# Wide tiles past TensorE in three heads of the last attention layer of a four-layer graph network

## The chip, the cores and the metric

The kernel runs on the 8 NeuronCores of one Trainium2 chip. Each core computes one graph of the batch (x[b], 1024 nodes by 128 features) and all cores run the same program; nothing passes between them. The metric is device microseconds of the slowest core. The kernel before takes 338.82 us, the median of three runs (338.6 to 340.09).

## What is computed

Four attention layers over one adjacency matrix (1024 x 1024, with self loops), each followed by a residual sum and a layer norm:

```
x = layernorm(x + L0(x)); x = layernorm(x + L1(x)); x = layernorm(x + L2(x)); x = layernorm(x + L3(x))
```

Only the last layer matters here, L3, with 4 heads of 32 features:

```
Wh = einsum('bnf,hfd->bhnd', x, W)
ei = einsum('bhnd,hd->bhn', Wh, a1);  ej = einsum('bhnd,hd->bhn', Wh, a2)
e = ei[:, :, :, None] + ej[:, :, None, :]
e = where(e > 0, e, 0.2 * e)
e = where(adj > 0, e, -9e15)
h = elu(softmax(e) @ Wh)
```

So a score is a leaky ReLU of a query term plus a key term, masked. No matrix product of queries and keys is needed; each head costs 1024 x 1024 elementwise scores, their exponential, and one product with the values.

## The kernel before, in words

**Tiles.** In the last layer ("layer 3" in the code) the scores of a head lie with keys on the partitions and queries along the row. A half tile is 128 keys (block j, 0 to 7) by 512 queries (half c, 0 or 1). A head has 16 half tiles, s % 16 = 8c + j, and the layer has 64 (heads 0 to 3 are steps s = 0 to 63). For a half tile:

- TensorE adds the mask into one of four PSUM banks (L1211, identity times mask_t) and subtracts the shift, a row over the queries that keeps the exponential in range (L1226, a matrix with one row of -1 times a row buffer). The mask product opens the bank, or adds to what ScalarE put there.
- The leaky part is done in one of two ways. Either ScalarE writes a ReLU of the query terms plus the key term into the bank beforehand (L800), and the exponential reads PSUM; or VectorE takes it after the scores (settle, L1743: max and add into arg) and the exponential reads SBUF. The table SETTLED says which tiles go by VectorE: five in head 0, six in heads 1 and 2 each, thirteen in head 3.
- ScalarE takes the exponential into prob (L813), a ring of 16 half tiles.
- TensorE weighs the values with it, two half tiles at a time (weigh_pair, L1257), five steps behind. After each half, the sums are copied out of PSUM (half_done, L1760), turned back (turn_back, L1268), and divided by their sums (half_scaled, L1770 to L1772).

**Order.** Each engine runs one loop over s in program order, written out by hand, with semaphores between the engines. On VectorE the steps of head n also carry the maxima for head n+1: eight maxima of 1024 keys for each block of queries (take_max, L1434, keys in SBUF plus adj_n), placed by MAX_NEXT, and the shift of each half (find_shift, L1444 to L1451), placed by FIND_NEXT. In head 0 the shifts of head 1 stand at steps 9 and 13, in heads 1 and 2 those of the next head at steps 5 and 12 of 16.

**Rows by DMA.** The terms of all heads (8 x 512 for each half, L660 and L661 on ScalarE) are stored to row_d in DRAM (L467). SP then spreads a row over all partitions: key terms (load_keys, L471, into two slots of qs) and query terms (load_rows, L477, into ks). The shift of head n (nshift, a column of 128 for each of eight blocks) is put into a row buffer of TensorE by four small DMAs for each half (place_shift, L483). SP's order for n = 1 to 3: shift half 0, shift half 1, rows of head n+1, and for n = 1 the keys of head 3.

**The way in.** After the norm of layer 2's result TensorE makes the key terms of both halves, VectorE takes eight maxima of half 0 and four of half 1 with the key terms in PSUM (L1434), with the sums of values (L1404) and the columns of key and query terms (L1392 to L1395) between them, then the first shift. TensorE waits for the second columns (cols L1395), opens the banks (L1207), turns the shift into a row (L962), makes the head rows of half 1 (L952), and begins the scores. The remaining four maxima of half 1 stand in VectorE's steps 0 to 3 (MAX_FIRST).

**The way out.** The last half is copied from PSUM (L1760), turned back, scaled (L1770 to L1775), added to x (L1474), and goes through the ELU (L687 on ScalarE, L1478), block statistics and variances (L1459, L1464), the root on ScalarE and the norm.

**GpSimd** makes the masks in layer 1 (adj_n L572, mask_t L575, the diagonal L578 to L587), eight small multiplications in head 0 of layer 3 (L592, from step 10 on) and two sums near the end (L597).

Of the kernel before, what the change touches and what calls it, by code (L numbers as in the profile page):

```python
# [20 lines left out]
P = 128  # L21
# [4 lines left out]
H = 4  # L26
# [42 lines left out]
MAX_FIRST = {0: 4, 1: 5, 2: 6, 3: 7}  # L69
# [30 lines left out]
def build(nc, t):  # L100
    with ExitStack() as ctx:
# [106 lines left out]

        shmx = sb("shmx", [P, 4])
# [5 lines left out]
        nshift = sb("nshift", [P, 2, BLOCKS])  # L215
# [8 lines left out]
        s_split = sem("s_split")  # L224
# [14 lines left out]
        s_at_again = sem("s_at_again")  # L239
# [70 lines left out]
        s_keys = [sem(f"s_keys{n}") for n in range(H)]  # L310
        s_si8 = [sem(f"s_si8{n}") for n in range(H)]
        s_place = [[sem(f"s_place{n}{c}") for c in range(2)] for n in range(H)]
# [16 lines left out]
        def bank_of(stage, c, what):  # L329
# [8 lines left out]
            if stage == 3:  # L338
                return {"xT": (6, 0), "keys": (7, 4), "si": (0, 6), "col": (2, 2), "v": (3, 5), "hrow": (6, 5),
                        "place": (3, 4)}[what][c]  # L340
# [50 lines left out]

        def by_act(layer, s):
            return s % TILES not in SETTLED[layer][s // TILES]

# [3 lines left out]
        def settled(layer, s):  # L398
            return s + 1 - bent(layer, s)
# [4 lines left out]
        def need_bank(eng, layer, s):  # L404

            e = s - RING
            if e >= 0 and by_act(layer, e):
                eng.wait_ge(s_exp[layer], e + 1)
            elif e >= 0:
                eng.wait_ge(s_settle[layer], settled(layer, e))  # L410
# [37 lines left out]
        def _(sp):  # L448
# [24 lines left out]
            def load_rows(n):  # L473

                need(sp, s_score[3], TILES * (n - 1))
                sp.wait_ge(s_stored[1], 16 * 2)
                sp.dma_start(si8[3][n], row_d[1, n:n + 1, :].to_broadcast([P, NODES])).then_inc(s_si8[n], 16)  # L477

            def place_shift(n, c):

                sp.wait_ge(s_shift[3], 2 * n + c + 1)
                for it in blocks(c):
# [25 lines left out]
        def _(pool):  # L508
# [57 lines left out]
            for j in range(BLOCKS):  # L566
                if j == RELOAD_AT:
                    pool.wait_ge(s_clip, 2 * QUADS)
                    for k in range(BLOCKS):
                        pool.dma_start(mask_t[:, k, :], t["adj_t"][k * P:(k + 1) * P, :]).then_inc(s_at_again, 16)  # L570
# [22 lines left out]
            pool.wait_ge(s_spare, BLOCKS)  # L593
            for c in range(2):
# [5 lines left out]
        def _(act):  # L600
# [189 lines left out]
            def heads(layer):  # L790
                total = TILES * HEADS[layer]

                def relu(s):
# [6 lines left out]
                    act.activation(ps[:, s % RING, :], si8[layer][n][:, cut(c)], ACT.Relu,  # L800
                                   bias=cols[layer][:, n, 3, j:j + 1]).then_inc(s_relu[layer], 1)

                def exps(s):
                    n, j, r = s // TILES, s % BLOCKS, s % DEEP
                    if by_act(layer, s):
                        act.wait_ge(s_score[layer], s + 1)
                        src, bias = ps[:, s % RING, :], cols[layer][:, n, 4, j:j + 1]
# [7 lines left out]
                for c in range(2):  # L815
                    act.wait_ge(s_ev["col"], ev("col", layer, c))
# [6 lines left out]
                if layer == 3:  # L823
                    heads_rows(1)
                act.wait_ge(s_open[layer], bent(layer, RING - 1))
                for s in range(total):
                    if layer == 2 and s == ELU3:
                        below_zero(3, 0)
                    exps(s)
                    r = s - 1 + RING  # L830
                    if r < total and by_act(layer, r):
                        relu(r)
# [19 lines left out]
            below_zero(4, 0)  # L852
            below_zero(4, 1)
# [8 lines left out]
        def _(pe):  # L862
# [329 lines left out]
            def heads(layer):  # L1192
                wide = F // HEADS[layer] + 1
                total, lag = TILES * HEADS[layer], LAGS[layer]

                for name in ("si", "v") + (("vsum",) if layer == 3 else ()):
                    pe.wait_ge(s_ev[name], ev(name, layer, 0))
                pe.wait_ge(s_ev["col"], ev("col", layer, 1))
                for bank in range(RING):
                    if bank == RING - 1:  # L1200
                        place_shift(layer, 0)
                        if layer == 3:
                            heads_rows(1)
                        pe.wait_ge(s_placed[layer], 1)

                    if by_act(layer, bank):
                        pe.matmul(ps[:, bank, :], ident_b[:, :], mask_t[:, 0, 0:HALF], start=True, stop=True,  # L1207
                                  skip_group_check=True).then_inc(s_open[layer], 1)

# [3 lines left out]
                def scores(s):  # L1213
                    n, tt = s // TILES, s % TILES
                    c, j, r = tt // BLOCKS, tt % BLOCKS, s % RING
# [22 lines left out]
                def weigh(s):  # L1238
# [5 lines left out]
                    for it in range(IB):  # L1244
                        acc = ps[:, 6 - 2 * c + it // 2, it % 2 * wide:(it % 2 + 1) * wide]
# [4 lines left out]
                def weigh_pair(s):  # L1250
# [4 lines left out]
                    pe.wait_ge(s_exp[3], s + 2)  # L1255
# [24 lines left out]
                for s in range(total + lag):  # L1280
                    if s < total:
# [49 lines left out]
        def _(dve):  # L1331
# [106 lines left out]
            def find_shift(layer, n, c):  # L1438
# [12 lines left out]
                dve.scalar_tensor_tensor(nshift[:, n % 2, at], best, SLOPE, shift[:, at], ALU.mult, ALU.max  # L1451
# [270 lines left out]
            def heads(layer):  # L1722
# [10 lines left out]
                def settle(s):  # L1733
# [3 lines left out]
                    elif s % TILES < RING:  # L1737
                        dve.wait_ge(s_si8[n], 16)
                    dve.wait_ge(s_score[layer], s + 1)

                    need(dve, s_exp[layer], max((e + 1 for e in range(s) if not by_act(layer, e)
# [142 lines left out]
```

## Time and profile before

| | us |
|---|---|
| median of three runs | 338.82 |
| the profiled execution | 338.75 |
| its span on the slowest core (core 7), first to last instruction | 337.0 |
| spans of the eight cores | 333.2 to 337.0 |
| last layer, first score to last weighing, core 7 | 239.5 to 323.6 |

The profile shows one execution on the slowest core. Times within it count from the first instruction. PE is TensorE's matmuls, PEld its weight loads, DVE is VectorE, ACT ScalarE, POOL GpSimd, SP the queue that issues most DMAs. L1743 is line 1743 of the kernel before.

### The profile page before, as it was taken

How to read it: one execution, taken by the hardware profiler on the slowest of the kernel's cores; microseconds unless marked ns; L12 is line 12 of the kernel's file. 1: busy time of each engine (PE TensorE's matmuls, PEld its weight loads, DVE VectorE, ACT ScalarE, POOL GpSimd, SP SyncE). 2: the span in 40 equal slices, each digit the busy share in tenths (PEclk: the TensorE clock that was granted, in tenths of full speed). 3: DMA queues.
4: the chain of work that ended last, by engine and by line, in shares of the span. 5: the costliest groups of instructions: out<-in, count | busy, mean ns of one | idle time of the engine just before them, and what ended most of it. 6: DMA issues, size and time to landing. Idle time of an engine off the chain costs nothing.

```text
span 337.0 us, 5901 instructions; the slowest of 8 cores (333.2 to 337.0 us)
## 1 busy us (share of the span) xinstructions
PE 276.4 (82%) x2063; PEld 148.3 (44%) x2063; DVE 264.4 (78%) x627; ACT 215.3 (64%) x354; POOL 126.3 (37%) x130
## 2 busy tenths in 40 slices
PE   3889999677298899997997799974988989899950
PEld 2432333114135677775765459942422333233320
DVE  3689999976978989999886481789359878886664
ACT  2478999573147878876853177541766787778623
POOL 2743564545699999998100010100006400001100
PEclk9979999799679999999999589998779999999995
DMA  5684564002407920000000000000070401000002
GB/s 115 82 141 103 81 92 65 0 2 61 127 0 93 196 58 2 3 2 0 2 2 3 0 0 3 0 1 6 12 179 1 125 2 45 19 2 0 1 0 62
DMA packets 12530, 14.23 MB, mean 42 GB/s; under 512 B 4979, under 2 KB 7539, under 8 KB 12502
## 3 DMA queue, kind: packets, MB, share of 16 engines
q0 software_dynamic: 3840, 7.08, 13.9%
q1 hardware_dynamic: 8230, 6.58, 7.6%
q8 instruction: 16, 0.26, 0.3%
q10 hardware_dynamic: 432, 0.21, 0.3%
q14 instruction: 12, 0.10, 0.2%
HBM read 17.19 MB, written 0.59 MB: 53 GB/s over the span
## 4 chain that ended last, share of the span: by engine, by line
PE 43%; DVE 18%; issue 11%; ACT 5%; DVEq 0%; ACTq 0%
PE ps L1115 7%; PE ps L1257 5%; PE ps L1105 4%; PE ps L1125 4%; PE ps L1246 4%; PE ps L1211 4%; PE ps L1226 3%; DVE vf L1434 3%; DVE arena L1640 2%; PE ps L962 2%; PE ps L1268 2%; DVE bns L1459 2%; DVE mask_n L1743 2%; PE ps L983 1%; ACT ps L800 1%
## 5 line engine op out<-in xcount | busy, mean ns | idle before, releaser
L813 ACT ACTIVATE arena<-mask_n,cols 128x512 f32<-128x512 f32 x38 | 27.3, 724 | 26.4 <-DVE mask_n L1743 26.3
L782 ACT ACTIVATE arena<-arena,shmx 128x1024 f32<-128x1024 f32 x32 | 36.8, 1150 | 5.9 <-DVE shmx L1640 5.0
L1640 DVE CUSTOM_DVE_ANT_0 arena<-ps,mask_n 128x1024 f32<-128x1024 f32 x32 | 38.9, 1216 | 0.2
L1562 DVE SCALAR_TENSOR_TENSOR arena<-ps,mask_t 128x1024 f32<-128x1024 f32 x32 | 37.5, 1214 | 1.4 <-PE ps L1002 1.2
L1211 PE MATMUL ps<-mask_t,ident_b 128*128 128x512 bf16 x80 | 31.7, 396 | 7.9 <-ACT ps L800 7.9
L715 ACT ACTIVATE arena<-arena 128x1024 f32<-128x1024 f32 x32 | 32.6, 1049 | 3.5 <-DVE arena L1562 3.1
L1257 PE MATMUL ps<-arena,v 128*33 128x512 f32 x128 | 34.2, 617 | 0.0
L1115 PE MATMUL ps<-ident,arena 128*128 128x128 f32 x256 | 33.7, 274 | 0.3 <-ACT arena L753 0.3
L1434 DVE CUSTOM_DVE_ANT_0 vf<-qs,adj_n 128x1024 bf16<-128x1024 f32 x24 | 29.1, 1224 | 4.1 <-DMA qs<-row_d 3.0
L1115 PEld LDWEIGHTS ps<-ident,arena 128*128 128x128 f32 x256 | 29.2, 140 | 5.8 <-issue 2.1
L572 POOL TENSOR_SCALAR adj_n<-adj_n 128x1024 bf16<-128x1024 bf16 x8 | 29.4, 3671 | 3.6 <-DVE mask_n L1581 3.0
L575 POOL TENSOR_SCALAR mask_t<-mask_t 128x1024 bf16<-128x1024 bf16 x8 | 29.0, 3627 | 0.6
L813 ACT ACTIVATE arena<-ps,cols 128x512 f32<-128x512 f32 x42 | 28.2, 677 | 0.2 <-PE ps L1226 0.2
L1226 PE MATMUL ps<-rowst,sel 128*128 128x512 f32 x48 | 27.6, 602 | 0.0
L1105 PE MATMUL ps<-ks,qs 96*128 96x512 f32 x64 | 23.9, 456 | 4.1 <-DVE shmx L1640 3.7
L1743 DVE SCALAR_TENSOR_TENSOR mask_n<-ks,cols,ps 128x512 f32<-128x512 f32 x25 | 18.3, 744 | 10.5 <-PE ps L1226 7.0
L549 POOL TENSOR_TENSOR cT<-cT,arena 128x512 f32<-128x512 f32 x13 | 16.7, 1281 | 25.7 <-DVE arena L1576 25.7
L1647 DVE COPY arena<-ps 128x512 f32<-128x512 f32 x32 | 22.0, 688 | 5.0 <-PE ps L1115 4.8
L1211 PEld LDWEIGHTS ps<-mask_t,ident_b 128*128 128x128 bf16 x80 | 8.3, 104 | 39.3 <-issue 16.0
L592 POOL TENSOR_SCALAR arena<-vtot,alone 128x128 f32<-128x128 f32 x8 | 8.8, 1114 | 41.2 <-ACT vtot L680 41.2
L753 ACT ACTIVATE arena<-ps 128x512 f32<-128x512 f32 x32 | 19.1, 597 | 7.9 <-PE ps L1115 7.6
L597 POOL TENSOR_TENSOR cT<-cT,arena 128x384 f32<-128x384 f32 x2 | 2.0, 1004 | 49.4 <-DVEq L1776 49.4
(183 smaller groups left out, 574.4 us busy)
## 6 DMA issues: line engine op xcount, KB each, us to landing
mask_t<-in_adj_t POOLq DMA_DIRECT2D x16, 256.0 KB, 9.0
adj_n<-in_adj_n POOLq DMA_DIRECT2D x8, 256.0 KB, 4.7
qs<-row_d SPq DMA_DIRECT2D x3, 512.0 KB, 6.4
ks<-row_d SPq DMA_DIRECT2D x3, 512.0 KB, 4.3
ks<-flat SPq DMA_DIRECT2D x12, 64.0 KB, 2.9
qs<-flat POOLq DMA_DIRECT2D x12, 64.0 KB, 2.7
qs<-flat SPq DMA_DIRECT2D x12, 64.0 KB, 5.6
x<-in_x SPq DMA_DIRECT2D x2, 256.0 KB, 5.6
```

The lines of the kernel that those rows point to most:

```text
L572: pool.tensor_scalar(adj_n[:, j, :], adj_n[:, j, :], 0.0, -BIG, ALU.is_le, ALU.mult).then_inc(s_mask3, 1)
L715: act.activation(prob0[:, n % 3, 2 * g:2 * g + 2, :], arg0[:, (2 * n + g) % 3, :, :], ACT.Exp, scale=2.0 * CLIP).then_inc(s_exp0, 1)
L782: act.activation(prob1[:, n % RING1, :], prob1[:, n % RING1, :], ACT.Exp, scale=-1.0, bias=shmx[:, n % 4:n % 4 + 1], accum_out=den[:, n:n ...
L813: act.activation(prob[:, r, :], src, ACT.Exp, bias=bias).then_inc(s_exp[layer], 1)
L1105: mm = pe.matmul(ps[:, 2 * (n % 2) + k, :], qs[0:3 * D, h, i * P:(i + 1) * P], ks[0:3 * D, h, cut(k)], start=True, stop=True)
L1115: mm = pe.transpose(ps[:, 4 + k, m * P:(m + 1) * P], prob1[:, n % RING1, j * P:(j + 1) * P], ident[:, :])
L1211: pe.matmul(bank, ident_b[:, :], mask_t[:, j, cut(c)], start=opens, stop=False, skip_group_check=True)
L1226: pe.matmul(ps[:, r, :], sel[:, :], rows_of[layer][n][:, cut(c)], start=False, stop=True, skip_group_check=True).then_inc(s_score[layer], 1)
L1257: pe.matmul(ps[ODD * k:ODD * k + W3, 6 + c, :], v3[:, n, j + k, :], prob[:, (s + k) % DEEP, :], start=j == 0, stop=j == BLOCKS - 2, skip_g ...
L1434: dve.tensor_tensor_reduce(junk[:, maxima[layer][0] % 2, 0:terms.shape[1]], terms, mask, 1.0, LOWEST, ALU.add, ALU.max, accum_out=to).then ...
L1562: dve.scalar_tensor_tensor(arg0[:, (2 * n + g) % 3, :, :], ps[:, at:at + 2, :], -0.5, mask_t[:, j, cut(c)].unsqueeze(1).to_broadcast([P, 2 ...
L1640: dve.tensor_tensor_reduce(prob1[:, n % RING1, :], pf[:, 2 * (n % 2) * HALF:(2 * (n % 2) + 2) * HALF], mask_n[:, i, :], 1.0, -LEAST, ALU.a ...
```

## The change

- Ten pairs of half tiles become wide tiles of 128 keys by 1024 queries: blocks 5, 6, 7 of head 1, blocks 4, 6, 7 of head 2, blocks 3, 5, 6, 7 of head 3. They don't go through TensorE's mask and shift products. GpSimd takes mask minus shift (minus, two buffers), VectorE the max and add (settle_wide, two buffers, at the step before), ScalarE one 1024-wide exponential at step 8c + j with c = 0; the step with c = 1 is skipped. The weighings stay as they are.
- For that the shift must lie on all partitions. After the eight places of a head's shift SP waits for them, stores the row to DRAM (shift_d), waits, and spreads it over all partitions into lowered (spread_shift), before it loads the next head's rows.
- SETTLED becomes (7, 9, 11, 13, 15), (14), (14), (1, 4, 9, 12); tile 14 of heads 1 and 2 is a wide one, so VectorE settles no half tile there. FIND_NEXT and MAX_NEXT stay.
- Four maxima of half 0 move from ahead of the first shift into VectorE's steps 0 and 1; the sum of values and the second columns move behind the first shift. TensorE opens two banks before the first shift, and the third and fourth behind the head rows.
- At the end ScalarE copies the last half from PSUM, and VectorE takes block statistics and variances of half 0 before the last scaling.
- GpSimd waits for each reloaded mask block by itself.

```diff
-THIRD = (1, 4, 6, 9, 12, 15)
-SETTLED = {2: (EVEN,), 3: ((7, 9, 11, 13, 15), THIRD, THIRD, (0, 1, 3, 4, 6, 7, 9, 10, 11, 12, 13, 14, 15))}
+WIDE = {1: (5, 6, 7), 2: (4, 6, 7), 3: (3, 5, 6, 7)}
+SETTLED = {2: (EVEN,), 3: ((7, 9, 11, 13, 15), (14,), (14,), (1, 4, 9, 12))}
...
-MAX_FIRST = {0: 4, 1: 5, 2: 6, 3: 7}
+MAX_FIRST = {2: {0: (4,), 1: (5,), 2: (6,), 3: (7,)}, 3: {0: (4, 5), 1: (6, 7)}}
...
+        shift_d = nc.dram_tensor("shift_d", (H, NODES), F32, kind="Internal").ap()
+        lowered = k0[:, :, :].bitcast(F32)
+        minus = [vf[1][:, :, :].rearrange("p t f -> p (t f)"), v2[:, :, :].rearrange("p t f -> p (t f)")[:, 0:NODES]]
...
             def place_shift(n, c):
                 sp.wait_ge(s_shift[3], 2 * n + c + 1)
+                if n >= 2:
+                    sp.wait_ge(s_score[3], place_of(3, TILES * (n - 1) - 1) + 1)
...
+            def spread_shift(n):
+                for c in range(2):
+                    sp.wait_ge(s_place[n][c], 16 * IB)
+                sp.dma_start(shift_d[n:n + 1, :], rows_of[3][n][0:1, :].bitcast(F32)).then_inc(s_kept, 16)
+                sp.wait_ge(s_kept, 16 * n)
+                need(sp, s_minus, sum(e < TILES * (n - 1) for e in wides))
+                sp.dma_start(lowered[:, n % 2, :], shift_d[n:n + 1, :].to_broadcast([P, NODES])).then_inc(s_lowered[n], 16)
...
             for n in range(1, H):
                 for c in range(2):
                     place_shift(n, c)
+                spread_shift(n)
                 if n + 1 < H:
                     load_rows(n + 1)
...
-            pool.wait_ge(s_at_again, 16 * BLOCKS)
             for j in range(BLOCKS):
+                pool.wait_ge(s_at[j], 16 * 2)
                 pool.tensor_scalar(mask_t[:, j, :], mask_t[:, j, :], 0.0, -BIG, ALU.is_le, ALU.mult).then_inc(s_mask2, 1)
...
+            def mask_less_shift(k):
+                n, j = wides[k] // TILES, wides[k] % BLOCKS
+                pool.wait_ge(s_lowered[n], 16)
+                need(pool, s_wide, k - 1)
+                pool.tensor_tensor(minus[k % 2], mask_t[:, j, :], lowered[:, n % 2, :], ALU.subtract).then_inc(s_minus, 1)
...
+                    if wide(layer, s):
+                        k = wides.index(s)
+                        act.wait_ge(s_wide, k + 1)
+                        need(act, s_av[layer], s + BLOCKS - DEEP + 1)
+                        act.activation(prob[:, r:r + BLOCKS + 1:BLOCKS, :],
+                                       first_si8[:, k % 2, :].rearrange("p (c n) -> p c n", n=HALF), ACT.Exp,
+                                       bias=cols[layer][:, n, 1, j:j + 1]).then_inc(s_exp[layer], 1)
+                        return
...
             below_zero(4, 0)
+            act.wait_ge(s_av[3], TILES * H)
+            act.activation(turnedc[0:FOLD, 1, :], ps[0:FOLD, 7, :], ACT.Copy).then_inc(s_accfree[3], 1)
             below_zero(4, 1)
...
+                    open_bank(0)
+                    open_bank(1)
+                    place_shift(3, 0)
+                    pe.wait_ge(s_ev["hrow"], ev("hrow", 3, 0))
+                    heads_rows(1)
+                    pe.wait_ge(s_ev["col"], ev("col", 3, 1))
+                    open_bank(2)
+                    pe.wait_ge(s_ev["v"], ev("v", 3, 0))
+                    pe.wait_ge(s_ev["vsum"], ev("vsum", 3, 0))
+                open_bank(3)
...
+                def settle_wide(k):
+                    n, j = wides[k] // TILES, wides[k] % BLOCKS
+                    dve.wait_ge(s_si8[n], 16)
+                    dve.wait_ge(s_minus, k + 1)
+                    if k == 0:
+                        dve.wait_ge(s_relu[3], bent(3, TILES - 1))
+                    elif k >= 2:
+                        dve.wait_ge(s_exp[3], exped(3, wides[k - 2]))
+                    dve.scalar_tensor_tensor(first_si8[:, k % 2, :], si8[3][n], cols[3][:, n, 2, j:j + 1], minus[k % 2],
+                                             ALU.max, ALU.add).then_inc(s_wide, 1)
...
                 for s in range(total + lag + 1):
-                    if s < total and not by_act(layer, s):
+                    if s < total and not by_act(layer, s) and not wide(layer, s):
                         settle(s)
+                    if layer == 3 and s + 1 in wides:
+                        settle_wide(wides.index(s + 1))
...
             columns(3, 0)
-            value_sums(0)
-
-            for k in range(1, BLOCKS):
+            for k in range(1, IB):
                 take_max(3, k, 0, 0)
             for k in range(IB):
                 take_max(3, k, 0, 1)
-                if k == 1:
-                    columns(3, 1)
             find_shift(3, 0, 0)
+            columns(3, 1)
+            value_sums(0)
             heads(3)
```

## Rows read from the trace of the kernel before

**Rows 1.** The page, part 1: span, busy time of the engines.

```profile
span 337.0 us, 5901 instructions; the slowest of 8 cores (333.2 to 337.0 us)
PE 276.4 (82%) x2063; PEld 148.3 (44%) x2063; DVE 264.4 (78%) x627; ACT 215.3 (64%) x354; POOL 126.3 (37%) x130
```

**Rows 2.** Windows, heads 1, 2, 3: stretch, length, busy by engine, PEclk, DMA share, GB/s.

```profile
262.00:281.00 19.00, 17.63 (x80) 6.05 (x79) 15.98 (x32) 14.76 (x25) 2.91 (x4) 1.00 0.21 56
281.00:301.00 20.00, 18.00 (x80) 6.24 (x80) 16.30 (x35) 15.83 (x26) 0.00 (x0) 1.00 0.10 27
301.60:319.60 18.00, 18.00 (x81) 6.28 (x80) 12.33 (x24) 12.54 (x20) 2.01 (x2) 1.00 0.02 1
```

**Rows 3.** Timeline of VectorE: second-half shifts of heads 1, 2 and 3.

```profile
261.84 0.16 DVE L1451 SCALAR_TENSOR_TENSOR nshift<-top,shift 128x4 f32<-128x4 f32 x1
281.51 0.16 DVE L1451 SCALAR_TENSOR_TENSOR nshift<-top,shift 128x4 f32<-128x4 f32 x1
301.78 0.16 DVE L1451 SCALAR_TENSOR_TENSOR nshift<-top,shift 128x4 f32<-128x4 f32 x1
```

**Rows 4.** Timeline of TensorE: two half tiles with their weighings, and the last weighings.

```profile
297.09 0.39 PE L1211 MATMUL ps<-mask_t,ident_b 128*128 128x512 bf16 x1
297.56 0.39 PE L1211 MATMUL ps<-mask_t,ident_b 128*128 128x512 bf16 x1
298.11 1.05 PE L1257 MATMUL ps<-arena,v 128*33 128x512 f32 x4
...
321.69 1.91 PE L1257 MATMUL ps<-arena,v 128*33 128x512 f32 x8
```

**Rows 5.** Groups by line (VectorE, ScalarE), then ScalarE's timeline at tiles 20 and 21.

```profile
L1743 DVE SCALAR_TENSOR_TENSOR mask_n<-ks,cols,ps 128x512 f32<-128x512 f32 x25 | 18.3, 744 | 10.5 <-PE ps L1226 7.0
L1562 DVE SCALAR_TENSOR_TENSOR arena<-ps,mask_t 128x1024 f32<-128x1024 f32 x32 | 37.5, 1214 | 1.4 <-PE ps L1002 1.2
L782 ACT ACTIVATE arena<-arena,shmx 128x1024 f32<-128x1024 f32 x32 | 36.8, 1150 | 5.9 <-DVE shmx L1640 5.0
...
269.76 0.72 ACT L813 ACTIVATE arena<-mask_n,cols 128x512 f32<-128x512 f32 x1 [1.41 <-DVE mask_n L1743]
271.00 0.67 ACT L813 ACTIVATE arena<-ps,cols 128x512 f32<-128x512 f32 x1
```

**Rows 6.** GpSimd: lines L582, L597, L549 (min/median/max ns); a page group; timeline.

```profile
L582 POOL TENSOR_TENSOR mask_t<-mask_t,anti x8: 416/422/427, 156.0 to 158.7; 128x128 bf16<-128x128 bf16 x8
L597 POOL TENSOR_TENSOR cT<-cT,arena x2: 1001/1004/1007, 306.4 to 315.3; 128x384 f32<-128x384 f32 x2
L549 POOL TENSOR_TENSOR cT<-cT,arena x13: 1260/1278/1317, 29.5 to 76.0; 128x512 f32<-128x512 f32 x13
L575 POOL TENSOR_SCALAR mask_t<-mask_t 128x1024 bf16<-128x1024 bf16 x8 | 29.0, 3627 | 0.6
...
155.97 3.12 POOL L582 TENSOR_TENSOR mask_t<-mask_t,anti 128x128 bf16<-128x128 bf16 x8
```

**Rows 7.** SP's timeline (issues), and issues with KB each and us to landing.

```profile
240.34 0.73 SPq L467 DMA_DIRECT2D row_d<-arena  x2
241.93 0.35 SPq L471 DMA_DIRECT2D qs<-row_d  x1
281.70 2.37 SPq L483 DMA_DIRECT2D rowst<-nshift  x4
...
rowst<-nshift SPq DMA_DIRECT2D x8, 0.5 KB, 2.1
qs<-row_d SPq DMA_DIRECT2D x1, 512.0 KB, 6.4
ks<-row_d SPq DMA_DIRECT2D x1, 512.0 KB, 4.3
ks<-row_d SPq DMA_DIRECT2D x1, 512.0 KB, 3.6
```

**Rows 8.** Timeline of GpSimd and VectorE, 256 to 264.9 us, and line L592.

```profile
257.17 0.60 POOL L592 TENSOR_SCALAR arena<-vtot,alone 128x128 f32<-128x128 f32 x1
257.29 1.32 DVE L1434 CUSTOM_DVE_ANT_0 vf<-qs,adj_n 128x1024 bf16<-128x1024 f32 x1
257.75 2.39 POOL L592 TENSOR_SCALAR arena<-vtot,alone 128x128 f32<-128x128 f32 x1
258.54 1.21 DVE L1434 CUSTOM_DVE_ANT_0 vf<-qs,adj_n 128x1024 bf16<-128x1024 f32 x1
...
L592 POOL TENSOR_SCALAR arena<-vtot,alone x8: 597/830/2391, 256.1 to 263.2; 128x128 f32<-128x128 f32 x8
```

**Rows 9.** Timeline of VectorE, way in: first of eleven maxima, shift, waits.

```profile
226.92 0.69 DVE L1404 TENSOR_REDUCE vsum<-ps 128x128 f32<-128x512 f32 x1
227.65 0.69 DVE L1434 CUSTOM_DVE_ANT_0 vf<-ps,adj_n 128x512 bf16<-128x512 f32 x1
235.42 0.16 DVE L1451 SCALAR_TENSOR_TENSOR nshift<-top,shift 128x4 f32<-128x4 f32 x1
243.49 0.69 DVE L1407 TENSOR_REDUCE w<-ps 128x128 f32<-128x512 f32 x1 [5.22 <-ACT v L675]
248.35 1.23 DVE L1434 CUSTOM_DVE_ANT_0 vf<-qs,adj_n 128x1024 bf16<-128x1024 f32 x1 [3.04 <-DMA qs<-row_d]
```

**Rows 10.** Windows of 1 us, columns as in rows 2; then TensorE's timeline.

```profile
239.00:240.00 1.00, 1.00 (x4) 0.47 (x3) 0.00 (x0) 0.75 (x2) 0.00 (x0) 0.50 0.00 0
240.00:241.00 1.00, 1.00 (x7) 0.72 (x6) 0.00 (x0) 0.83 (x2) 0.00 (x0) 1.00 0.00 0
...
233.79 1.44 PE L1207 MATMUL ps<-mask_t,ident_b 128*128 128x512 bf16 x3 [4.06 <-DVE cols L1395]
239.54 0.61 PE L1211 MATMUL ps<-mask_t,ident_b 128*128 128x512 bf16 x1
```

**Rows 11.** Timeline of VectorE, way out.

```profile
323.75 0.69 DVE L1760 COPY arena<-ps 97x512 f32<-97x512 f32 x1
327.57 0.87 DVE L1459 BATCH_NORM_STATS2 bns<-w 128x6 f32<-128x128 f32 x4
328.90 0.69 DVE L1478 SCALAR_TENSOR_TENSOR w<-xT,w 128x512 f32<-128x512 f32 x1
```

More of the change, by code:

```diff
@@ L390, in acc_done, with wide, place_of, bank_at @@
             return (BLOCKS - 1) * c + j
+        def wide(layer, s):
+            return layer == 3 and s % BLOCKS in WIDE.get(s // TILES, ())
         def by_act(layer, s):
-            return s % TILES not in SETTLED[layer][s // TILES]
+            return s % TILES not in SETTLED[layer][s // TILES] and not wide(layer, s)
+        scored = {layer: [s for s in range(TILES * HEADS[layer]) if not wide(layer, s)] for layer in (2, 3)}
+        wides = [s for s in range(TILES * HEADS[3]) if wide(3, s) and s % TILES < BLOCKS]
+        def place_of(layer, s):
+            return sum(e <= s for e in scored[layer]) - 1
+        def bank_at(layer, s):
+            return place_of(layer, s) % RING
+        def exped(layer, s):
+            s = s - BLOCKS if wide(layer, s) and s % TILES >= BLOCKS else s
+            return sum(not (wide(layer, e) and e % TILES >= BLOCKS) for e in range(s + 1))
         def bent(layer, s):
@@ L398, in settled @@
         def settled(layer, s):
-            return s + 1 - bent(layer, s)
+            return sum(not wide(layer, e) and not by_act(layer, e) for e in range(s + 1))
         def arg_at(layer, s):
@@ L404, in need_bank @@
         def need_bank(eng, layer, s):
[L406 to L409, printed above, removed]
+            at = place_of(layer, s) - RING
+            if at < 0:
+                return
+            e = scored[layer][at]
+            if by_act(layer, e):
+                eng.wait_ge(s_exp[layer], exped(layer, e))
+            else:
                 eng.wait_ge(s_settle[layer], settled(layer, e))
@@ L813, in exps @@
                     act.activation(prob[:, r, :], src, ACT.Exp, bias=bias).then_inc(s_exp[layer], 1)
-                for c in range(2):
-                    act.wait_ge(s_ev["col"], ev("col", layer, c))
+                act.wait_ge(s_ev["col"], ev("col", layer, 0 if layer == 3 else 1))
                 for s in range(RING - 1):
@@ L828, in heads @@
                         below_zero(3, 0)
[L829 to L832, printed above, removed]
+                    if not wide(layer, s) or s in wides:
+                        exps(s)
+                    if not wide(layer, s):
+                        at = place_of(layer, s) - 1 + RING
+                        if at < len(scored[layer]) and by_act(layer, scored[layer][at]):
+                            relu(scored[layer][at])
                     if s == VALUES_AT:
@@ L1192, in heads, with open_bank @@
             def heads(layer):
-                wide = F // HEADS[layer] + 1
+                width = F // HEADS[layer] + 1
                 total, lag = TILES * HEADS[layer], LAGS[layer]
[L1196 to L1204, printed above, removed]
+                def open_bank(bank):
                     if by_act(layer, bank):
@@ L1208, in heads @@
                                   skip_group_check=True).then_inc(s_open[layer], 1)
+                pe.wait_ge(s_ev["si"], ev("si", layer, 0))
+                if layer == 2:
+                    pe.wait_ge(s_ev["v"], ev("v", 2, 0))
+                    pe.wait_ge(s_ev["col"], ev("col", 2, 1))
+                    for bank in range(3):
+                        open_bank(bank)
+                    place_shift(2, 0)
+                    pe.wait_ge(s_placed[2], 1)
+                else:
+                    open_bank(0)
[8 more added lines that the diff above has]
+                open_bank(3)
+                if layer == 3:
+                    pe.wait_ge(s_placed[3], 1)
                 def add_mask(bank, j, c, opens):
@@ L1280, in heads @@
                 for s in range(total + lag):
-                    if s < total:
+                    if s < total and not wide(layer, s):
                         scores(s)
@@ L1795, in heads @@
                     e = s - lag - 1
-                    if e >= 0 and e % BLOCKS == BLOCKS - 1:
+                    if e >= 0 and e % BLOCKS == BLOCKS - 1 and (layer == 2 or e < total - 1):
                         half_done(e)
```

64 lines of the change are left out of this document (37 added, 27 removed).

## The prediction, made before the changed kernel was run

> **What bounds the kernel now.** I read the page for the shares of the span, the windows view for the stage that changes, the timeline for each engine in it, and the DMA view for the one new thing, a chain of transfers. Over the whole span TensorE is busy 82% and VectorE 78% [rows 1], which says little for one stage. By head of the last layer [rows 2], TensorE is busy 17.6 of 19 us and 18.0 of 20 us in heads 1 and 2 and 18.0 of 18 us in head 3; VectorE has 16.0, 16.3 and 12.3 us, ScalarE 14.8, 15.8 and 12.5 us. So head 3 is bound by TensorE, and heads 1 and 2 by TensorE and VectorE nearly together. Relieving TensorE is worth about 3 us in a head at most, before VectorE is the bound.
>
> What the shares don't show is a loop that goes once round in each head. VectorE takes eight maxima for the next head and finds its shift in two halves; the second half of the shift is written at 261.84, 281.51 and 301.78 us [rows 3]. That loop takes 19.7 and 20.3 us now, and nothing in the new head waits long for it: its second half is needed eight tiles later. The last weighing product ends at 323.6 us (321.69 + 1.91) [rows 4], 21.8 us after the last shift.
>
> **The wide tiles.** Ten wide tiles replace 20 half tiles on TensorE. A half tile costs it a mask and a shift product, about 0.5 us (they start at 297.09 and 297.56, the next pair of weighings at 298.11) [rows 4], so 10 us of TensorE go. On ScalarE 20 exponentials at 0.6 us pitch become ten; a 1024-wide one lasts 1.15 us [rows 5]: nothing gained or lost of note. VectorE did 25 half tiles in heads 1 to 3 at 0.75 us [rows 5]; it will do four (tile 14 of heads 1 and 2 falls in the wide ones) and ten wide ones. Their price is a wide operation with one operand in PSUM, 1.21 us [rows 5]; I take 1.2. GpSimd's wide subtraction is not in the trace: its two-input operations take 0.42 us for 128 elements, 1.00 for 384 and 1.28 for 512 [rows 6]. The last two give 2.1 ns an element, so 2.4 us for 1024; the upper bound is 3.63 us, the slowest 1024-wide GpSimd operation there is (two operations, bf16) [rows 6]. The lower bound is 2.0 us, twice the 384-wide one.
>
> **What the wide tiles wait for.** Each needs the whole shift row on all partitions. After the second half of the shift, SP now does three transfers in series. First the four places: issue takes 2.37 us for four, the last starts about 4.1 - 2.1 = 2.0 us after the shift and lands 2.1 us later [rows 7], so 4.1 us. Then the row to DRAM: the like store of the key rows is issued at 240.34 and lets SP go on at 241.93 [rows 7], 1.6 us. Then 512 KB to all partitions: 6.4 us for the first of three together, 4.3 for the first of two, 3.6 alone [rows 7]. Behind it the new program issues two more in head 1 (rows and keys), one in head 2, none in head 3. So the row is there 12.1, 10.0 and 9.3 us after the shift. The cover is short. ScalarE starts the exponential of tile 21 at 271.00 now, 9.2 us after the shift, and 1.41 us of that is a wait for a half tile of VectorE that goes [rows 5]; without it ScalarE is there after some 8 us. With a subtraction and a wide operation behind the row, ScalarE waits for 12.1 + 2.4 + 1.2 - 8 = 8 us or more. ScalarE and VectorE are in order: behind ScalarE's wait are all later exponentials and ReLUs, behind VectorE's wait at step 20 are the maxima 3 to 7 of the next head. So the delay feeds the next shift, and the loop itself becomes the bound: shift, SP, three transfers, GpSimd, VectorE, shift.
>
> **The shared port.** The eight small GpSimd multiplications last 0.60 us alone, but 2.39 us where two of VectorE's maxima (1.22 us each, both inputs in SBUF) lie over them: it starts at 257.75 and ends at 260.14, so its own 0.60 began at about 259.5, as the second maximum ended [rows 8]. They take turns, whatever the order. Both new operations read two operands from SBUF, so a subtraction (2.4) and a wide operation or a maximum (1.2) lie behind each other. The Trainium skill (SBUF — State Buffer, "Who interferes with whom") has the rule: a VectorE instruction with two SBUF inputs and a GpSimd one that reads SBUF exclude each other for the whole instruction, in either direction. By that rule the sum is the serial one below; the rows agree for GpSimd waiting for VectorE, and VectorE never met a long GpSimd operation.
>
> **The sum**, from one second-half shift to the next.
> - Head 1: row 12.1; two subtractions 4.8, two wide operations and maximum 3 3.6, third subtraction 2.4 (over the first-half shift and a copy), third wide operation 1.2, together 12.0; then maxima 4 to 7 at 1.15 pitch 4.6, one scaling 0.9, shift 0.3. That is 29.9 against 19.7: +10.2.
> - Head 2: 10.0, then 13.2 (maximum 2 also lies behind the first wide tile), then 5.8: 29.0 against 20.3: +8.7.
> - Head 3: 9.3, four subtractions and wide operations in turns 14.4, the last wide exponential 1.15, then five pairs of weighings at 0.98 and one turning back at 1.0: 30.8 against 21.8: +9.0.
> Together +27.9. The 10 us saved on TensorE don't come off: it waits.
>
> **The way in.** Now the sum of values, eleven maxima and the second columns lie before the first shift on VectorE (226.9 to 235.4) [rows 9], and TensorE stands idle from 229.7 to 233.8 us and is then at half clock until 240 (0.50 against 1.00, 1.2 against 2.4 GHz) [rows 10]. New: four of those maxima (0.61 each), the sum (0.7) and columns (0.5) go behind the shift: 3.7 us earlier. If the clock holds, the 3.9 us from shift to first score shrink by some 1.2. But the head rows on ScalarE now stand behind a ReLU that waits for the third bank, about 1.0 us. All of head 0 behind 248.35 hangs on the keys of head 1, whose transfer follows those rows [rows 9]. So the gain is 3.7 - 1.0 = 2.7 to 3.9 (with the clock); I take 3.0. The four moved maxima fit where VectorE is idle for 5.2 us (238.3 to 243.5) [rows 9].
>
> **The way out.** Block statistics and variances of half 0 (327.57 to 328.9) lie now between the last add and the last but one [rows 11]; they move ahead of a wait of VectorE: -1.3 us. The copy on ScalarE instead of VectorE: 0.6 for 0.69, nothing.
>
> **At nothing:** the wait for each reloaded mask block instead of for all. GpSimd goes from one loop to the next with 0.6 us idle, and the result is done at 159 us, well before the next layer begins [rows 6]. The 8.8 us of small multiplications end at 264.9, long before the first new subtraction.
>
> Sum: 338.75 (the profiled execution; its span is 337.0, and it lies 0.07 below the median of 338.82) + 27.9 - 3.0 - 1.3 = 362.35, so 362 us.
>
> **Rivals.**
> - *No turns at the port.* The long GpSimd operation is let through beside VectorE, or is cut in pieces by it. The blocks of 12.0, 13.2 and 14.4 become 9.4, 9.4 and 10.8: 10.0 us less, 352.4. For it: the maxima never lengthened by more than 0.1 us [rows 8]. The stall on the row remains.
> - *Dear subtraction.* At 3.63 us ten of them cost 12.3 more: 374. For it: GpSimd's bf16 rows; against: 0.42 us for bf16 fits the line of the f32 ones [rows 6]. A milder one is TensorE at half clock in the last leg after its waits, five pairs at 1.8 instead of 0.98: +4.
> - *Faster.* VectorE has no tie to scores in heads 1 and 2 any more, so it could run ahead of ScalarE and have the shift ready a head early. Place: the loop; it decides if shift to row plus subtraction and wide operation fit in the about 8 us of cover. Then heads 1 and 2 fall to VectorE's 16 us plus waits (-2.5 each), head 3 to TensorE's 14 (-3.6): 338.75 - 8.6 - 4.3 = 325.9. Against it: three transfers whose shortest rows give 2.0 + 1.9 + 1.6 + 3.6 = 9.1 us before GpSimd starts.
> - *Even.* Stalls of 1 to 2 us a head that the way in and out pay back: 338 to 340. The same rows speak against it.
>
> **How the numbers follow.** Turns at the port, 362: 0.55. No turns, 352: 0.26. Dear subtraction, 374: 0.09. Faster, 326: 0.07. Even: 0.03. The range goes from 352.4 less the shortest transfers in all heads (-2.7) and the full clock gain (-1), 348, up to 372, which takes in half the dear case or the clock in the last leg; about 0.15 lie outside. A difference of 0.5% (1.7 us) is about what a measurement of this kernel can tell. Faster by more than that 0.07, within 0.03, slower 0.90.
>
> **What would show it.** In the changed profile: wide exponentials with some 8 to 10 us of ScalarE idle before the first in each head, released by VectorE's wide operation, that by GpSimd, that by a DMA; shift to shift 29 to 30 us; TensorE at 0.50 in those gaps; GpSimd's subtraction at 2.4 us when alone and longer beside maxima; first score near 235.8 us instead of 239.5. It is wrong if the row lands under 6 us after the shift, if the waits for the subtraction are short, or if heads 1 to 3 take under 18 us each.

## The result, and the profile after

The changed kernel takes 361.86 us (median of four runs, 361.19 to 362.81) against 338.97 us before (median of four runs): the ratio is 1.067, 95% interval 1.064 to 1.071. The profiled execution took 361.89 us, with a span of 360.1 us on core 4, the slowest there. Some runs of these kernels are about 4% longer, with the cores of one die at a lower granted clock; the ratios and the traces here are of the others.

The timeline of VectorE on core 4 gives the second-half shifts of heads 1, 2 and 3, to hold against [rows 3]:

```profile
258.29 0.16 DVE L1527 SCALAR_TENSOR_TENSOR nshift<-top,shift 128x4 fp32r<-128x4 f32 x1
286.77 0.16 DVE L1527 SCALAR_TENSOR_TENSOR nshift<-top,shift 128x4 fp32r<-128x4 f32 x1
316.21 0.16 DVE L1527 SCALAR_TENSOR_TENSOR nshift<-top,shift 128x4 fp32r<-128x4 f32 x1
```

and the timeline of TensorE the last weighings:

```profile
346.05 1.91 PE L1333 MATMUL ps<-arena,v 128*33 128x512 f32 x8
```

So the whole difference of the spans, 360.1 - 337.0 = 23.1 us, is the sum of five stretches:

| stretch | before | after | change | forecast |
|---|---|---|---|---|
| start to the second shift of head 1 | 261.84 | 258.29 | -3.55 | -3.0 |
| to that of head 2 | 19.67 | 28.48 | +8.8 | +10.2 |
| to that of head 3 | 20.27 | 29.44 | +9.2 | +8.7 |
| to the end of the last weighing | 21.8 | 31.75 | +9.9 | +9.0 |
| to the end of the span | 13.4 | 12.1 | -1.3 | -1.3 |

What fills the loop of head 1 is in the timelines of SP, GpSimd, VectorE and ScalarE. SP stores the row and spreads it:

```profile
262.35 0.24 SPq L518 DMA_DIRECT2D shift_d<-qs  x1
263.57 0.33 SPq L521 DMA_DIRECT2D k<-shift_d  x1
```

GpSimd starts when it has landed, 10.8 us after the shift:

```profile
269.12 2.13 POOL L638 TENSOR_TENSOR vf<-mask_t,k 128x1024 f32<-128x1024 bf16 x1 [7.76 <-DMA k<-shift_d]
271.20 2.13 POOL L638 TENSOR_TENSOR v<-mask_t,k 128x1024 f32<-128x1024 bf16 x1
274.56 3.04 POOL L638 TENSOR_TENSOR vf<-mask_t,k 128x1024 f32<-128x1024 bf16 x1 [1.22 <-DVE mask_n L1832]
```

VectorE (L1832 is the wide operation, L1510 the maximum) and ScalarE (L859 is the wide exponential):

```profile
271.35 3.07 DVE L1832 SCALAR_TENSOR_TENSOR mask_n<-ks,cols,vf 128x1024 f32<-128x1024 f32 x1 [7.02 <-issue]
274.34 1.27 DVE L1832 SCALAR_TENSOR_TENSOR mask_n<-ks,cols,v 128x1024 f32<-128x1024 f32 x1
275.54 3.15 DVE L1510 CUSTOM_DVE_ANT_0 vf<-qs,adj_n 128x1024 bf16<-128x1024 f32 x1
279.73 1.27 DVE L1832 SCALAR_TENSOR_TENSOR mask_n<-ks,cols,vf 128x1024 f32<-128x1024 f32 x1
...
274.45 2.35 ACT L859 ACTIVATE arena<-mask_n,cols 128x1024 f32<-128x1024 f32 x2 [7.35 <-DVE mask_n L1832]
281.04 1.15 ACT L859 ACTIVATE arena<-mask_n,cols 128x1024 f32<-128x1024 f32 x1 [4.24 <-DVE mask_n L1832]
```

The reader is to see two things. First, VectorE stands idle for 7.0 us and ScalarE for 7.4 us for one row (8.2 and 6.3 us in heads 2 and 3), and the maximum for block 3 of the next head comes behind them in VectorE's order. Second, the turns at the port: the second subtraction begins at 271.20, the first wide operation would begin at 271.35, and it lasts 3.07 us instead of 1.27. The maximum lasts 3.15 us instead of 1.22, the third subtraction 3.04 instead of 2.13. Here VectorE waits for GpSimd, which no row of before showed. The Trainium skill (SBUF — State Buffer, "Who interferes with whom") lets the second of the two block until the first is done; the traces agree in both directions: the subtraction ends at 273.33, and the wide operation 1.09 us behind it, nearly its own 1.27.

TensorE is told by one line of its timeline and by the windows view (stretch, length, busy by engine, granted clock, DMA share, GB/s):

```profile
279.87 1.92 PE L1344 MATMUL ps<-fold,arena 97*128 97x33 f32 x8 [12.28 <-DVE arena L1848]
...
274.00:282.00 8.00, 2.13 (x10) 2.05 (x10) 7.89 (x9) 3.26 (x3) 3.04 (x1) 0.50 0.03 0
290.00:300.00 10.00, 7.04 (x31) 1.97 (x30) 2.15 (x6) 3.64 (x6) 2.52 (x2) 1.00 0.33 106
331.00:346.00 15.00, 12.38 (x42) 4.72 (x42) 9.07 (x10) 7.64 (x10) 6.60 (x4) 0.61 0.00 1
```

It idles for 12.3 us and comes back at half clock (0.50). In the last leg it is busy for 12.4 of 15 us at 0.61, where the same head ran at 1.00 before [rows 2].

### The profile page after: what moved, and what is told of

Same layout as the page of the kernel before. It is cut to its first block, busy times and chain, and to the rows that moved or that the text cites. A ratio compares the mean times of both kernels' runs of the same rounds, so it can differ in the third digit from the quotient of the medians.

```text
span 360.1 us, 5805 instructions; the slowest of 8 cores (353.7 to 360.1 us)
## 1 busy us (share of the span) xinstructions
PE 271.6 (75%) x2014; PEld 147.3 (41%) x2023; DVE 273.1 (76%) x615; ACT 213.8 (59%) x346; POOL 150.3 (42%) x140
## 4 chain that ended last, share of the span: by engine, by line
PE 33%; issue 20%; DVE 17%; ACT 4%; POOL 3%; DMA 1%; SPq 0%; DVEq 0%; ACTq 0%; POOLq 0%
PE ps L1177 6%; PE ps L1187 4%; PE ps L1167 4%; PE ps L1322 4%; DVE mask_n L1832 3%; DVE vf L1510 2%; PE ps L1333 2%; DVE arena L1716 2%; PE ps L1302 2%; POOL vf L638 1%; PE ps L1024 1%; DVE bns L1535 1%; PE ps L1045 1%; PE ps L1287 1%; POOL v L638 1%
## 5 line engine op out<-in xcount | busy, mean ns | idle before, releaser
L1333 PE MATMUL ps<-arena,v 128*33 128x512 f32 x128 | 37.0, 676 | 5.9 <-ACT arena L859 5.9
L1510 DVE CUSTOM_DVE_ANT_0 vf<-qs,adj_n 128x1024 bf16<-128x1024 f32 x24 | 30.8, 1304 | 3.7 <-DMA qs<-row_d 2.7
L859 ACT ACTIVATE arena<-mask_n,cols 128x1024 f32<-128x1024 f32 x10 | 11.5, 1150 | 34.3 <-DVE mask_n L1832 34.2
L1344 PE MATMUL ps<-fold,arena 97*128 97x33 f32 x64 | 11.2, 327 | 27.3 <-DVE arena L1848 26.6
L1287 PE MATMUL ps<-mask_t,ident_b 128*128 128x512 bf16 x53 | 23.1, 437 | 4.6 <-ACT ps L850 4.6
L1302 PE MATMUL ps<-rowst,sel 128*128 128x512 f32 x42 | 26.4, 651 | 0.0
L1344 PEld LDWEIGHTS ps<-fold,arena 97*128 97x128 f32 x64 | 10.2, 243 | 35.1 <-DVE arena L1848 31.8
L638 POOL TENSOR_TENSOR vf<-mask_t,k 128x1024 f32<-128x1024 bf16 x5 | 11.6, 2314 | 29.3 <-DMA k<-shift_d 26.9
```

Source lines behind the costliest of these rows:

```text
L1302: pe.matmul(ps[:, r, :], sel[:, :], rows_of[layer][n][:, cut(c)], start=False, stop=True, skip_group_check=True).then_inc(s_score[layer], 1)
L1333: pe.matmul(ps[ODD * k:ODD * k + W3, 6 + c, :], v3[:, n, j + k, :], prob[:, (s + k) % DEEP, :], start=j == 0, stop=j == BLOCKS - 2, skip_g ...
L1510: dve.tensor_tensor_reduce(junk[:, maxima[layer][0] % 2, 0:terms.shape[1]], terms, mask, 1.0, LOWEST, ALU.add, ALU.max, accum_out=to).then ...
```

## The experiments

Two theories stood against each other. **Loop:** the time is set by a chain in series (shift, three transfers, GpSimd, VectorE in order, next shift), so each microsecond on it counts. **Work:** the wide tiles cost by what GpSimd and VectorE have to do, the port above all, and the transfers are hidden or beside the point. Each time below is the median of the runs named. Those of one kernel still lie up to 3 us apart (before: 337.92 to 340.97), so a single run says nothing of 1 or 2 us.

**The ways in and out alone** (four runs). The wide tiles are out, the old split between VectorE and ScalarE is back, the rest of the change stays:

```diff
-WIDE = {1: (5, 6, 7), 2: (4, 6, 7), 3: (3, 5, 6, 7)}
+WIDE = {}
...
-                spread_shift(n)
```

> No wide tiles, the old split between VectorE and ScalarE, the new ways in and out. My theory (the wide tiles alone cost, through the loop from shift to shift; the ways gain 3.6 us in and 1.3 us out): 338.9 - 4.9 = 334.0 us, 333 to 335. Rival (the ways cost part of the 23 us, by the head rows behind a ReLU or the copy on ScalarE): 338 us or more.

Measured 334.46 us, ratio to before 0.987 (0.984 to 0.990). So the ways gain 4.5 us and the wide tiles lose 361.86 - 334.46 = 27.4 us; the sum had -4.3 and +27.9.

**The row straight from its columns** (four runs).

```diff
             def place_shift(n, c):
                 sp.wait_ge(s_shift[3], 2 * n + c + 1)
+                sp.dma_start(shift_d[n, cut(c)].rearrange("(t p) -> p t", p=P), nshift[:, n % 2, c * IB:(c + 1) * IB],
+                             allow_slow_non_contiguous=True).then_inc(s_kept, 16)
+                if c == 1:
+                    spread_shift(n)
```

> The shift goes from its columns straight to DRAM with one transfer for each half, ahead of the four places, and is spread at once. Loop theory: the row is on all partitions some 6.6 us after the shift instead of 10.8, 10.7 and 8.8 us, and every microsecond comes off the end: -4.2 -4.1 -2.2 = -10.5, 351.4 us (354 if the store of single elements takes 3 us instead of 2). Rival (the heads are bound by the work of GpSimd and VectorE in turns, not by latency): under 3 us gained, 359 us or more.

Measured 405.02 us (ratio 1.195, 1.190 to 1.200): the edit does the contrary of what it was meant to. The store of 512 single elements takes some 16 us. In SP's timeline it is issued at 258.16, and the spreading that waits for it at 274.48:

```profile
258.16 0.37 SPq L508 DMA_DIRECT2D shift_d<-nshift  x1
274.48 0.34 SPq L522 DMA_DIRECT2D k<-shift_d  x1
```

As a test of the theory it serves all the same. GpSimd starts on the rows at 282.28, 325.11 and 368.48 us; the shifts are written at 257.97, 299.94 and 343.84. That is 24.3, 25.2 and 24.6 us after the shift instead of 10.8, 10.7 and 8.8: later by 13.5, 14.5 and 15.8, together 43.8 us. The kernel became slower by 405.02 - 361.86 = 43.2 us. So a delay of the shift comes out at the end nearly one to one, as the loop has it and the work does not. It is not shown that the row for the wide tiles is what counts in it: TensorE's places of the second half stand behind the store here and wait too.

**Without GpSimd's subtraction** (one run).

```diff
-                mask_less_shift(k)
+                pass
...
-                    dve.wait_ge(s_minus, k + 1)
+                    dve.wait_ge(s_lowered[n], 16)
...
-                                             ... minus[k % 2],
+                                             ... lowered[:, n % 2, :],
```

> GpSimd's subtraction is left out; VectorE's wide operation takes the spread shift itself, so the mask is missing in the wide tiles. Loop theory: from the row's landing to the last wide operation of a head 5.9, 7.1 and 6.2 us instead of 11.9, 12.9 and 15.0: -6.0 -5.8 -8.8 = -20.6, 341.3 us, with ScalarE still waiting 5 us or more for the first wide tile of each head. Rival (GpSimd and its port are the whole cost): the wait is gone and the time is that of the ways without wide tiles or less, 334 us or less.

Measured 346.1 us: 15.8 less, where 20.6 were expected. Its loops take 21.3 and 22.6 us (shifts at 260.11, 281.38, 304.03), shorter by 7.2 and 6.8. ScalarE still waits before the first wide exponential of each head, but 2.1, 3.4 and 4.7 us, not 5 or more. The stretch from the last shift to the last weighing takes 28.2 us instead of 31.75 and gives 3.6 of the 8.8 us expected. In it GpSimd's absence gives 7.7 us (from the row to the end of the last wide exponential 7.3 us instead of 15.05), but the row lands 2.2 us later (11.0 us after the shift, not 8.8), and from there to the last weighing 2.0 us more pass (9.9 for 7.9): TensorE has come out of its wait at half clock, four products in 1.92 us instead of 1.05, and works to the end without a pause. The first shift comes 1.8 us later on this core, in a stretch that the edit does not touch. Against the rival, the time stays 12 us above the ways alone with GpSimd's subtractions out of the picture.

**One SBUF operand** (one run). The wide operation and the maxima of heads 1 to 3 become reductions with one input:

```diff
-                    dve.scalar_tensor_tensor(first_si8[:, k % 2, :], si8[3][n], cols[3][:, n, 2, j:j + 1], minus[k % 2],
-                                             ALU.max, ALU.add).then_inc(s_wide, 1)
+                    dve.tensor_reduce(first_si8[:, k % 2, 0:BLOCKS], minus[k % 2].rearrange("p (t f) -> p t f", f=P), AX.X,
+                                      ALU.max).then_inc(s_wide, 1)
```

> The maxima of heads 1 to 3 and the ten wide operations of VectorE become reductions of about the same length that read one operand from SBUF instead of two; GpSimd's subtraction stays. What is left out: the mask in those maxima, and the max and add of the wide tiles, so their weights are not the reference's. Port theory (an operation of VectorE with two SBUF inputs and GpSimd's subtraction take turns): the operations that lasted 3.07 and 3.15 us last 1.2, every subtraction 2.13, and the blocks of 11.9, 12.9 and 13.9 us from the row's landing to the last wide operation become 9.0, 9.2 and 9.7: -10.8, 351 us. Rival (VectorE waited there for the data, or for GpSimd in another way): lengths as before, 360 us or more.

This kernel leaves out the mask in those maxima, and the max and add in the wide tiles. Measured 351.16 us, 10.7 less, which is what the port alone was to cost. Timelines of GpSimd and VectorE:

```profile
271.68 2.13 POOL L638 TENSOR_TENSOR v<-mask_t,k 128x1024 f32<-128x1024 bf16 x1
273.77 2.14 POOL L638 TENSOR_TENSOR vf<-mask_t,k 128x1024 f32<-128x1024 bf16 x1
...
271.81 1.22 DVE L1835 TENSOR_REDUCE mask_n<-vf 128x8 f32<-128x1024 f32 x1 [7.43 <-issue]
273.91 1.22 DVE L1835 TENSOR_REDUCE mask_n<-v 128x8 f32<-128x1024 f32 x1 [0.89 <-POOL v L638]
275.05 1.21 DVE L1511 TENSOR_REDUCE top<-qs 128x1 f32<-128x1024 f32 x1
```

The same lengths beside each other, and nobody waits. From the row to the end of the last wide operation the heads take 8.9, 9.1 and 9.7 us (9.0, 9.2 and 9.7 expected). This is the rival "no turns at the port" of the prediction, built; it had been put at 352.4. By stretch the gain is 2.7, 5.3 and 2.4 us, where the prediction had 2.6, 3.8 and 3.6 for the turns, so the total fits better than its parts.

The reductions also write less than the operations that they replace. That this is what lets them through is spoken against by the changed kernel itself. A half tile of VectorE there has one operand in SBUF and one in PSUM and writes 512 columns to SBUF; it keeps its own length beside a subtraction that keeps its own:

```profile
330.25 0.73 DVE L1819 SCALAR_TENSOR_TENSOR mask_n<-ks,cols,ps 128x512 f32<-128x512 f32 x1
330.47 2.13 POOL L638 TENSOR_TENSOR vf<-mask_t,k 128x1024 f32<-128x1024 bf16 x1 [1.23 <-DVE mask_n L1832]
```

**Maxima ahead of the wait** (four runs). In heads 1 and 2 all maxima for the next head stand in steps 0 to 2; no work changes:

```diff
-... + ({0: 0, 2: 1, 3: 2, 5: 3, 8: 4, 9: 5, 10: 6, 12: 7},) * 2
+... + ({0: (0, 1, 2), 1: (3, 4, 5), 2: (6, 7)},) * 2
```

> In heads 1 and 2 all eight maxima for the next head and both its shifts stand in steps 0 to 2, ahead of the wide operations that wait for the row. Nothing is left out and no work changes. Loop theory (the in-order wait of VectorE in front of the next head's maxima closes the loop): the wait of head 1 stays (7 us of ScalarE), those of heads 2 and 3 go: the last weighing at about 318 instead of 348 us, 332 to 336 us in all, faster than the kernel before. Rival (turns at the port and GpSimd's 2.1 us for each wide tile bind): 355 us or more.

Measured 347.98 us, ratio to before 1.027 (1.024 to 1.030). The 13.9 us come from an order of instructions alone and speak for the loop, but the 332 to 336 was wrong by 12 us or more. VectorE's timeline shows what was late next:

```profile
270.20 3.15 DVE L1510 CUSTOM_DVE_ANT_0 vf<-qs,adj_n 128x1024 bf16<-128x1024 f32 x1
273.39 1.97 DVE L1526 SCALAR_TENSOR_TENSOR shift<-top,cols 128x4 f32<-128x4 f32 x1
275.39 0.16 DVE L1527 SCALAR_TENSOR_TENSOR nshift<-top,shift 128x4 fp32r<-128x4 f32 x1
...
286.70 0.69 DVE L1848 COPY arena<-ps 97x512 f32<-97x512 f32 x1 [4.65 <-PE ps L1333]
299.16 0.16 DVE L1527 SCALAR_TENSOR_TENSOR nshift<-top,shift 128x4 fp32r<-128x4 f32 x1
299.36 1.28 DVE L1832 SCALAR_TENSOR_TENSOR mask_n<-ks,cols,v 128x1024 f32<-128x1024 f32 x1
```

The shift of head 2 now meets GpSimd (1.97 us for an operation of 0.16), and the eight maxima for head 3 wait behind the copy of tile 23 and hold up the wide operation that ScalarE needs.

**Maxima spread** (four runs). Head 3's maxima 0 to 3 in steps 24 to 27, 4 to 7 in steps 32 to 35.

```diff
+ 24: [("max", 3, 0)], 25: [("max", 3, 1)], 26: [("max", 3, 2)], 27: [("max", 3, 3), ("shift", 3, 0)],
+ 32: [("max", 3, 4)], 33: [("max", 3, 5)], 34: [("max", 3, 6)], 35: [("max", 3, 7), ("shift", 3, 1)]
```

> As e4_run_ahead, but head 3's maxima 0 to 3 and first shift go to steps 24 to 27, ahead of VectorE's wait for the weighing of tile 23, and 4 to 7 to steps 32 to 35, one for each. Nothing is left out. Theory (what e4 had left was one more in-order wait: eight maxima in a row behind the copy of tile 23 at 286.7 and ahead of the wide operation for tile 36): the first wide operation of head 2 at 290 to 292 instead of 299.4, 339 to 341 us in all. Rival (e4's rest was the port and the clock): 346 us or more.

Measured 345.79 us, ratio to before 1.017 (1.013 to 1.022): 2.2 us better, not 8, and on the edge of what the rival allowed. The first wide operation of head 2 begins at 295.4, not at 290 to 292. With that the pure loop theory falls as a full account. The row of head 2 has landed by 283.65, and VectorE is what comes late: it works without a long pause from 279.6 to 295.4, and two of the maxima there last 2.86 and 3.15 us behind subtractions.

**The same with one SBUF operand** (one run).

> e5_spread_maxima with e8's reductions in place of the two-input operations of VectorE (the same is left out as there). If the port's turns are what e5 still pays over the ways without wide tiles (345.8 against 334.5), they go here as in e8 (-10.7): 335 us, 333 to 338. If VectorE's order of work and TensorE's clock make up that rest, it is 341 us or more.

Measured 341.12 us, so the 335 was missed. That is 4.7 us under the spread version, and 6.7 us over the ways alone remain. But this kernel is free of neither cause. The steps that find the shift (L1528 and L1529, 128x4) still read two operands from SBUF, and with the maxima moved they now meet the subtractions. ScalarE still waits for head 1's row, which no order of the maxima brings earlier:

```profile
269.43 1.45 DVE L1528 SCALAR_TENSOR_TENSOR shift<-top,cols 128x4 f32<-128x4 f32 x1
270.92 2.05 DVE L1529 SCALAR_TENSOR_TENSOR nshift<-top,shift 128x4 fp32r<-128x4 f32 x1
273.00 1.22 DVE L1834 TENSOR_REDUCE mask_n<-vf 128x8 f32<-128x1024 f32 x1
...
283.27 1.65 DVE L1528 SCALAR_TENSOR_TENSOR shift<-top,cols 128x4 f32<-128x4 f32 x1
284.96 2.06 DVE L1529 SCALAR_TENSOR_TENSOR nshift<-top,shift 128x4 fp32r<-128x4 f32 x1
...
294.32 1.15 DVE L1528 SCALAR_TENSOR_TENSOR shift<-top,cols 128x4 f32<-128x4 f32 x1
...
274.26 2.27 ACT L858 ACTIVATE arena<-mask_n,cols 128x1024 f32<-128x1024 f32 x2 [8.03 <-DVE mask_n L1834]
```

Five steps of 0.16 us take 8.4 us together, 7.6 more than their own length. The first two hold up the first wide operation: the subtraction ends at 270.86, the operation begins at 273.00. So the 4.7 us are not the whole price of the port in the spread version.

The windows of this kernel and of the ways alone, each to its last weighing (columns as above):

```profile
258.00:327.50 69.50, 53.72 (x219) 19.07 (x218) 51.63 (x69) 43.50 (x63) 23.19 (x12) 0.85 0.18 46
```

```profile
258.00:321.00 63.00, 58.63 (x261) 20.39 (x260) 48.89 (x100) 47.03 (x75) 6.24 (x7) 1.00 0.10 26
```

TensorE has fewer instructions (219 for 261), but waits between them and runs at 0.85 instead of 1.00. VectorE is busy for 2.7 us more, but 7.6 us of its time is the waiting at the port, so its own work is less, not more. ScalarE is busy for 3.5 us less.

**Wide tiles from head 2 on** (five runs). Head 1 by ScalarE but for four half tiles, the maxima one for each step:

```diff
-WIDE = {1: (5, 6, 7), 2: (4, 6, 7), 3: (3, 5, 6, 7)}
+WIDE = {2: (4, 6, 7), 3: (3, 5, 6, 7)}
```

> Wide tiles in heads 2 and 3 alone; head 1 has four half tiles by VectorE (9, 11, 13, 15) and the rest by ScalarE, with head 2's maxima one for each of steps 16 to 23 and head 3's at steps 26 to 38. Nothing is left out. Loop theory: with the row 10.8 us after the shift, head 2's row is there before its first wide tile and head 3's too, so ScalarE waits for no wide operation over 1 us; heads 1, 2, 3 take about 19, 16 and 15 us, the last weighing ends near 313: 325 to 328 us, faster than the ways alone (334.5). Rival (wide tiles cost more than they save even without the wait, by GpSimd's turns at the port): slower than 334.5 us.

Measured 344.05 us, ratio to before 1.012 (1.009 to 1.015). I was wrong by 17 us. The row of head 2 lands at 282.5, before its first wide tile, and ScalarE still waits 2.6, 1.9 and 1.8 us in that head, VectorE being busy for 9.8 of the 10 us from 290 on. Part of that is waiting at the port, and so are two steps of head 3's first shift just ahead, which take 1.98 and 2.07 us instead of 0.16. In the windows view:

```profile
290.00:300.00 10.00, 3.46 (x12) 2.41 (x12) 9.78 (x15) 5.74 (x8) 2.98 (x1) 0.63 0.01 0
```

**Wide tiles in head 3 alone** (ten runs), where VectorE has no maxima:

```diff
-WIDE = {1: (5, 6, 7), 2: (4, 6, 7), 3: (3, 5, 6, 7)}
+WIDE = {3: (5, 6, 7)}
```

> Three wide tiles in head 3 alone (5, 6, 7), where VectorE has no maxima; heads 1 and 2 have six half tiles each by VectorE, head 3 six; head 3's maxima stand one for each of steps 32 to 39, so that its row is there some 10.7 us later, at about step 48. Nothing is left out. If wide tiles pay where nothing waits for the row and no maximum meets GpSimd: 331 to 333 us, under the ways alone (334.5). Rival (the turns of three subtractions and three wide operations cost as much as TensorE saves): 334 us or more.

Measured 336.92 us, ratio to before 0.993 (0.990 to 0.995), against 0.987 (0.984 to 0.990) for the ways alone. In the friendliest place they still gain nothing over the ways: 2.5 us more, though part of that may come from the half tiles and maxima that this version also places otherwise. The fastest kernel of the study is the one without wide tiles.

## Why the prediction was right, point by point

The forecast was 362.0 us and the time 361.86. That is closer than its steps, and that close a number is luck: four terms were off by 0.5 to 1.4 us and they cancel.

- *Loop of head 1*, +10.2 forecast, +8.8 measured. The row landed 10.8 us after the shift, not 12.1: the spreading took 5.4 us (6.4 taken from the first of three [rows 7]), and the store held SP for 1.2, not 1.6. The subtraction took 2.13 us alone, not 2.4, but the block behind the row stayed at 11.9 us (12.0 forecast): the third subtraction came ahead of the maximum, so the first-half shift and the copy, 1.0 us together, did not lie under it as the sum had them.
- *Loop of head 2*, +8.7 against +9.2. The row landed after 10.7 us (10.0 forecast), though the spreading took 3.9 where 4.3 was taken. The places were the term that was too small: one of the four took 3.4 us to land, and the row's store began 5.5 us after the shift, not 4.1.
- *Last stretch*, +9.0 against +9.9. The row landed after 8.8 us (9.3 forecast) and GpSimd's turns took 13.9 us (14.4), but what follows them took 9.0 us where the sum had 7.05. TensorE came out of its wait at half clock and ran the weighing product at 339.12 in 1.93 us, at full clock 1.05. The sum priced that at nothing and named it among the rivals with +4; it came to about half.
- *The way in*, -3.0 against -3.55. The first score product starts at 235.58 us, where 235.8 was named. The maxima wait for the keys of head 1 until 244.45, 3.9 us earlier than before [rows 9].
- *The way out*, -1.3 as forecast, shown in the table; the ways together gave 4.5 us by themselves.
- *Turns at the port.* The rows of before had shown GpSimd waiting only. With one operand in SBUF 10.7 us go; the sum had 10.0 for them.
- *The signs.* ScalarE's waits before the first wide exponential were 7.4, 8.2 and 6.3 us, mostly under the 8 to 10 named.
- *The rivals.* Faster: it was to need shift to first wide exponential within about 8 us, and in head 1 that took 16.2 us. Even with the maxima put ahead the kernel stays slower than before (ratios 1.027 and 1.017). Dear subtraction: 2.13 us alone excludes it.
- *The 10 us saved on TensorE* stay out of sight in every version that has wide tiles.

What was thought too simply is how the 27.4 us divide. I had one loop with the port inside it. Alone, the order of the maxima gives back 13.9 us, up to 16.1 with them spread (361.86 to 345.79), and one operand in SBUF gives back 10.7. They are not simply added, since both together give 20.7 (361.86 to 341.12). Of the 6.7 us that then remain over the ways alone the trace shows three candidates: ScalarE's wait of 8.0 us for head 1's row, the shift steps at the port, and TensorE at 0.85. Their shares were not separated and stay open.

## What to carry to other kernels

Before moving work past a busy engine, write down what the new operand needs from the end of one round to the start of the next, every transfer and every in-order queue in it, and compare it with the cover: here 16 us of chain had 9 us of cover, and the chain went through the engine that makes the next round's start. Then look at what the helper engine shares with the one it helps: here GpSimd beside VectorE cost both their lengths where each read two operands from SBUF, and steps of 0.16 us waited as well. And take a combined change apart: the ways in and out, the small part of the forecast, were all of its gain.

## What the runs showed of the hardware

- VectorE's operations with two SBUF operands wait for a running subtraction of GpSimd, at both sizes seen: 1.27 us for 128x1024 became 3.07, and 0.16 us for 128x4 became 1.97 and 2.07. With one SBUF operand, neither was lengthened (1.22 and 2.13 us side by side; with the other operand in PSUM, 0.73 and 2.13).
- A store of 512 elements of 4 bytes, one for each of 128 partitions and four columns, into consecutive DRAM took some 16 us until the step that waited for it went on; four places of 128 such elements into one partition of SBUF land 2.1 us after issue each [rows 7].
- The subtraction of a spread f32 row from a 128x1024 bf16 mask takes GpSimd 2.13 us.
